# GpSimd multiplies one of three chunks of the gated product from fp32 integers; 18 instead of 8 identity transposes before the last maximum

## The edit

GpSimd takes chunk 1 of the product. ScalarE writes that chunk of `up`, and of `gate * sig`, as fp32 with a large constant added for rounding; GpSimd subtracts the constant from each, then multiplies them. VectorE multiplies chunks 0 and 2 only, reduces each, and reduces chunk 1 last. TensorE starts its transposes after two products of VectorE instead of three and runs 18 instead of 8. The first scale is made by the reciprocal alone, without a multiplication by 1.0; the counts waited for on `sc` go down by one everywhere.

```diff
+    POOLED = 1
+    up_pool = sb("up_pool", [128, B * S])
...
         pe.wait_ge(up_int, UNITS)
-        pe.wait_ge(o_done, FC)
-        keep_busy(pe, 8)
+        pe.wait_ge(o_done, FC - 1)
+        keep_busy(pe, 18)
         to_all(OUT)
         keep_busy(pe, 12)
...
-            act.activation(ints["up"][:, i // NTG, i % NTG * TG:(i % NTG + 1) * TG], ps[:, RING[k % len(RING)], :], ACT.Copy,
-                           scale=mul[:, UP:UP + 1]).then_inc(up_int, 1)
-        act.wait_ge(sc, 3 * GS + 3)
+            c, tokens = i // NTG, slice(i % NTG * TG, (i % NTG + 1) * TG)
+            if c == POOLED:
+                act.activation(up_pool[:, tokens], ps[:, RING[k % len(RING)], :], ACT.Identity, scale=mul[:, UP:UP + 1],
+                               bias=t["magic"][:, :]).then_inc(up_int, 1)
+            else:
+                act.activation(ints["up"][:, c, tokens], ps[:, RING[k % len(RING)], :], ACT.Copy, scale=mul[:, UP:UP + 1]).then_inc(up_int, 1)
+        act.wait_ge(sc, 3 * GS + 2)
         for c in range(1, FC):
+            if c == POOLED:
+                act.activation(prod[:, c, :], prod[:, c, :], ACT.Identity, scale=mul[:, GS:GS + 1], bias=t["magic"][:, :]).then_inc(gs_int[c], 1)
+                continue
             act.activation(ints["gs"][:, c, :], prod[:, c, :], ACT.Copy, scale=mul[:, GS:GS + 1]).then_inc(gs_int[c], 1)
...
+        pool.wait_ge(up_int, NTG * (POOLED + 1))
+        pool.tensor_scalar(up_pool[:, :], up_pool[:, :], -MAGIC, 1.0, ALU.add, ALU.mult).then_inc(whole, 1)
+        pool.wait_ge(gs_int[POOLED], 1)
+        pool.tensor_scalar(prod[:, POOLED, :], prod[:, POOLED, :], -MAGIC, 1.0, ALU.add, ALU.mult).then_inc(whole, 1)
+        pool.wait_ge(whole, 2)
+        pool.tensor_tensor(out_[:, POOLED, :], prod[:, POOLED, :], up_pool[:, :], ALU.mult).then_inc(o_pool, 1)
...
-            dve.wait_ge(sc, 3 * n + 1)
-            dve.reciprocal(inv[:, n:n + 1], step_[:, n:n + 1]).then_inc(sc, 1)
-            dve.wait_ge(sc, 3 * n + 2)
-            dve.tensor_scalar(mul[:, n:n + 1], inv[:, n:n + 1], unit[:, n:n + 1] if n != NORM else 1.0, None, ALU.mult).then_inc(sc, 1)
+            dve.wait_ge(sc, 3 * n + (n == NORM))
+            dve.reciprocal((mul if n == NORM else inv)[:, n:n + 1], step_[:, n:n + 1]).then_inc(sc, 1)
+            if n != NORM:
+                dve.wait_ge(sc, 3 * n + 1)
+                dve.tensor_scalar(mul[:, n:n + 1], inv[:, n:n + 1], unit[:, n:n + 1], None, ALU.mult).then_inc(sc, 1)
...
-        for c in range(FC):
+        for i, c in enumerate((0, 2)):
             dve.wait_ge(gs_int[c], 1)
             dve.wait_ge(up_int, NTG * (c + 1))
             dve.tensor_tensor(out_[:, c, :], ints["gs"][:, c, :], ints["up"][:, c, :], ALU.mult).then_inc(o_done, 1)
-            dve.wait_ge(o_done, c + 1)
+            dve.wait_ge(o_done, i + 1)
             partial(OUT, c, out_[:, c, :])
+        dve.wait_ge(o_pool, 1)
+        partial(OUT, POOLED, out_[:, POOLED, :])
```

More of the change, by code:

```diff
@@ L1439, in feed_forward @@
     gs_done, o_done, o_q0, o_q, o_int = (sem(n) for n in ("gs_done", "o_done", "o_q_first", "o_q", "o_int"))
+    whole, o_pool = sem("whole"), sem("o_by_pool")
     y_ready, y_done, y_stored = sem("y_ready"), sem("y_done"), sem("y_stored")
@@ L1509, in scalar @@
         nc.scalar.preload_act_table_set("sigmoid_and_others")
-        act.wait_ge(sc, 3 * NORM + 3)
+        act.wait_ge(sc, 3 * NORM + 2)
         for g in range(1, NTG):
@@ L1521, in scalar @@
             act.activation(sig_ints[:, c, :], sig[:, c, :], ACT.Copy, scale=65536.0).then_inc(sig_int, 1)
-        act.wait_ge(sc, 3 * UP + 3)
+        act.wait_ge(sc, 3 * UP + 2)
         for i in range(UNITS):
@@ L1525, in scalar @@
             act.wait_ge(mm_done, k + 1)
-            act.activation(ints["up"][:, i // NTG, i % NTG * TG:(i % NTG + 1) * TG], ps[:, RING[k % len(RING)], :], ACT.Copy,
-                           scale=mul[:, UP:UP + 1]).then_inc(up_int, 1)
-        act.wait_ge(sc, 3 * GS + 3)
+            c, tokens = i // NTG, slice(i % NTG * TG, (i % NTG + 1) * TG)
[5 more added lines that the diff above has]
+        act.wait_ge(sc, 3 * GS + 2)
         for c in range(1, FC):
+            if c == POOLED:
+                act.activation(prod[:, c, :], prod[:, c, :], ACT.Identity, scale=mul[:, GS:GS + 1], bias=t["magic"][:, :]).then_inc(gs_int[c], 1)
+                continue
             act.activation(ints["gs"][:, c, :], prod[:, c, :], ACT.Copy, scale=mul[:, GS:GS + 1]).then_inc(gs_int[c], 1)
-        act.wait_ge(sc, 3 * OUT + 3)
+        act.wait_ge(sc, 3 * OUT + 2)
         for b, n in CUTS[1:]:
@@ L1535, in gpsimd @@
     def gpsimd(pool):
-        pool.wait_ge(sc, 3 * GATE + 3)
+        pool.wait_ge(sc, 3 * GATE + 2)
         for c in range(1, FC):
             pool.tensor_scalar(ints["gate"][:, c, :], gate[:, c, :], mul[:, GATE:GATE + 1], 0.0, ALU.mult, ALU.add).then_inc(gate_int[c], 1)
+        pool.wait_ge(up_int, NTG * (POOLED + 1))
[4 more added lines that the diff above has]
+        pool.tensor_tensor(out_[:, POOLED, :], prod[:, POOLED, :], up_pool[:, :], ALU.mult).then_inc(o_pool, 1)
     def vector(dve):
@@ L1586, in vector @@
         over_all(NORM)
-        dve.wait_ge(sc, 3 * NORM + 3)
+        dve.wait_ge(sc, 3 * NORM + 2)
         dve.wait_ge(hT_ready, B)
@@ L1603, in vector @@
         over_all(GATE)
-        dve.wait_ge(sc, 3 * GATE + 3)
+        dve.wait_ge(sc, 3 * GATE + 2)
         dve.tensor_scalar(ints["gate"][:, 0, :], gate[:, 0, :], mul[:, GATE:GATE + 1], None, ALU.mult).then_inc(gate_int[0], 1)
@@ L1623, in vector @@
         over_all(GS)
-        dve.wait_ge(sc, 3 * GS + 3)
+        dve.wait_ge(sc, 3 * GS + 2)
         dve.tensor_scalar(ints["gs"][:, 0, :], prod[:, 0, :], mul[:, GS:GS + 1], None, ALU.mult).then_inc(gs_int[0], 1)
@@ L1638, in vector @@
         over_all(OUT)
-        dve.wait_ge(sc, 3 * OUT + 3)
+        dve.wait_ge(sc, 3 * OUT + 2)
         b, n = CUTS[0]
```

## What the kernel has to compute

```python
def act_qdq(x):                      # 16 bits, one scale for the whole tensor
    qmax = 2.0 ** (ACT_BITS - 1) - 1.0
    scale = jnp.maximum(jnp.max(jnp.abs(x)) / qmax, 1e-12)
    return jnp.clip(jnp.round(x / scale), -qmax - 1.0, qmax) * scale
x = act_qdq(x)
up = act_qdq(x @ lpbq_dequant(w_up).T)
gate = act_qdq(x @ lpbq_dequant(w_gate).T)
sig = fixed_qdq_u16(jax.nn.sigmoid(gate))
gate = act_qdq(gate * sig)
o = act_qdq(gate * up)
return o @ lpbq_dequant(w_down).T
```

## Baseline

| what | value |
|---|---|
| time, median of 3 (lowest to highest) | 377.92 us (376.96 to 378.16) |
| the profiled execution: its time, its span | 378.27 us, 376.5 us |
| busy over the span: PE, DVE, ACT, POOL | 80%, 79%, 66%, 46% |
| last piece of the chain of waits | DVE `h` L1647, from 373.76 for 0.48 us |
| down product (L1504) on the chain of waits | from 361.71 for 12.02 us, 96 matmul records |
| VectorE from 342 to 358 us | 16.0 us, no pause over 0.1 us |
| PE between 342 and 354 us | idle; granted clock 0.85, then 0.50 |
| first scale: step, reciprocal, multiply start at | 302.03, 302.22, 302.42 us; the next work at 302.61 |

### Profiler output for the unedited kernel

The page is one execution under the profiler, slowest core; times in us unless marked ns, Lnnn a source line. Parts: engine busy times, 40 slices in busy tenths (PEclk is TensorE's granted clock), DMA queues, the critical chain, the costliest instruction groups (busy, mean ns, idle before and its releaser), DMA issues.

```text
span 376.5 us, 9371 instructions
## 1 busy us (share of the span) xinstructions
PE 301.7 (80%) x3413; PEld 204.9 (54%) x3413; DVE 296.6 (79%) x649; ACT 250.2 (66%) x466; POOL 171.8 (46%) x175
## 2 busy tenths in 40 slices
PE   0747498887987987788998997999999899881197
PEld 0323266555656766566665665667676654330186
DVE  7756387987886858867688888988879578999973
ACT  1143969977998789984557766677777664956060
POOL 9143698999799699895003124182111302200000
PEclk9987659998997889986999999999999999997569
DMA  7545763654558375653223545343240000000003
GB/s 234 153 114 162 201 168 100 165 151 117 156 148 206 108 186 146 164 125 95 65 64 91 149 115 139 86 131 91 68 121 3 3 0 0 0 2 1 0 0 111
DMA packets 48845, 38.97 MB, mean 104 GB/s; under 512 B 36992, under 2 KB 41984, under 8 KB 48800
## 3 DMA queue, kind: packets, MB, share of 16 engines
q1 hardware_dynamic: 48800, 38.38, 37.9%
HBM read 28.15 MB, written 10.22 MB: 102 GB/s over the span
## 4 chain that ended last, share of the span: by engine, by line
PE 40%; DVE 23%; POOL 16%; issue 11%; ACT 7%; DMA 1%; POOLq 0%; DVEq 0%; SPq 0%; ACTq 0%
POOL S_score L977 9%; PE banks L1172 7%; POOL S_score L987 5%; PE banks L545 5%; PE banks L1184 4%; DVE F_part L1545 3%; PE banks L1488 3%; PE banks L1504 3%; PE banks L1155 3%; PE banks L1158 3%; DVE C_rowmax L1317 2%; PE banks L856 2%; DVE F_sig L1632 2%; DVE F_prod L1574 2%; PE banks L1196 2%
## 5 line engine op out<-in xcount | busy, mean ns | idle before, releaser
L977 POOL TENSOR_TENSOR S_score<-S_score,S_recip 128x768 f32<-128x768 f32 x32 | 58.1, 1817 | 10.7 <-ACT S_recip L933 9.2
L987 POOL TENSOR_SCALAR_AFFINE_SELECT S_score<-S_score 64x512 f32<-64x512 f32 x64 | 42.8, 669 | 6.9 <-POOL S_score L977 0.2
L1317 DVE TENSOR_REDUCE C_rowmax<-banks 128x4 f32<-128x512 f32 x64 | 43.7, 683 | 2.7 <-PE banks L1158 2.1
L1239 ACT ACTIVATE C_probT<-banks 128x512 f32<-128x512 f32 x64 | 38.2, 597 | 9.7 <-PE banks L1172 8.5
L1172 PE MATMUL banks<-early,S_recip 128*128 128x128 f32 x256 | 41.9, 286 | 0.4 <-ACT S_probT L940 0.3
L1231 ACT ACTIVATE S_recip<-banks,C_rowmax 128x128 f32<-128x128 f32 x64 | 23.6, 369 | 24.4 <-DVE S_recip L1326 24.3
L940 ACT ACTIVATE S_probT<-banks 128x768 f32<-128x768 f32 x32 | 26.4, 824 | 18.0 <-PE banks L856 17.9
L840 PE MATMUL banks<-S_krows,S_qrows 78*64 78x128 bf16 x768 | 31.3, 238 | 8.2 <-ACT S_score L926 6.0
L1009 DVE TENSOR_REDUCE banks<-S_score 128x4 f32<-128x512 f32 x32 | 22.1, 690 | 17.7 <-POOL S_score L987 17.7
L1326 DVE TENSOR_TENSOR S_recip<-C_rowmax,banks 128x384 f32<-128x384 f32 x64 | 35.0, 548 | 0.9
L840 PEld LDWEIGHTS banks<-S_krows,S_qrows 78*64 78x64 bf16 x768 | 26.0, 121 | 15.7 <-issue 8.9
(11 more groups left out here) (157 smaller groups left out, 691.3 us busy)
## 6 DMA issues: line engine op xcount, KB each, us to landing
S_krows<-rows_self SPq DMA_DIRECT2D x32, 288.0 KB
S_qrows<-rows_self SPq DMA_DIRECT2D x16, 288.0 KB
S_qrows<-rows_cross SPq DMA_DIRECT2D x16, 288.0 KB
S_krows<-rows_cross SPq DMA_DIRECT2D x16, 288.0 KB
rows_self<-P_self_part SPq DMA_DIRECT2D x32, 128.0 KB, 2.9
rows_cross<-P_cross_part SPq DMA_DIRECT2D x32, 128.0 KB, 3.8
x_sb<-in_x SPq DMA_DIRECT2D x4, 256.0 KB, 5.6
context<-in_ctxT SPq DMA_DIRECT2D x4, 256.0 KB, 5.3
```

What stands on the lines that cost most here:

```text
L977: pool.tensor_tensor(s, s, recip[:, n % 2, :, :, :], ALU.mult).then_inc(mul_done, 1)
L987: pool.affine_select(out=part, in_=part, compare_op=ALU.is_ge, fill=MASKED, base=0, pattern=[[0, 2 * PAIRS], [-1, HALF]], channel_multipli ...
L1239: act.activation(probT[n % 2][:, :, :], p_t[n % 2][:, :, :], ACT.Exp, scale=-1.0 / SQRT_HD).then_inc(exp_done, 1)
L1317: dve.tensor_reduce(rowmax[n % 2][:, :], p_s[n % 2][:, :, :], AX.X, ALU.max).then_inc(max_done, 1)
```

## On the chip

Change in run time: +0.32%.

The kernel became slower, by little: 378.72 us median of 22 executions against 377.8 us before, a ratio of 1.0032 with a 95% interval of 1.0018 to 1.0047, so 0.7 to 1.8 us more. The profiled execution took 378.0 us, its span is 376.2 us. A gain of 3.6 us was forecast.

The account below looks back on a forecast made before the run. VectorE was taken to bound the kernel where the change acts. Savings of 2.3 us (product), 0.2 us (first scale) and 1.1 us (clock) summed to 3.6 us, giving 374.3 us, range 373.3 to 376.4.

Parts of the forecast that it names:

- VectorE bounds this stretch, and a product taken from it is worth 2.3 us: From 344.4 to 358.0 us VectorE multiplies and reduces three chunks without pause; one of six operations less saves 2.3 us.
- GpSimd delivers at 352.4 us, a microsecond before VectorE needs the chunk, so the wait costs nothing: GpSimd's product of chunk 1 ends at 352.4 us, VectorE is free for it at 353.4; the wait costs nothing.
- the estimate of 4.85 us: GpSimd's product of 2048 elements, scaled by size from 1.82 us for 768, takes 4.85 us at worst.
- the strongest way to a slower kernel: GpSimd and VectorE slow each other on full chunks; product near 357.5 us, time 379.5 us; slower had a chance of 0.05.
- The price of GpSimd's pass, 2.5 us: GpSimd's subtraction of the constant from chunk 1 costs about 2.5 us, as its pass over 2048 elements did.
- The first scale loses 0.2 us: At the first scale one dependent operation goes, saving 0.2 us.
- The transposes bring the clock sooner, worth 1.1 us: TensorE's transposes begin at about 351.2 us, so the down product runs at full speed almost from the start: 1.1 us.
- The 8 us from the first transpose to the rise: TensorE's clock was assumed to rise again 8 us after work resumes with the transposes, before the down product.

Follow-up runs that it names:

- more transposes: The changed kernel with 26 transposes added before the spread of up's maximum, 100 after the next spread, 36 instead of 18 before the last maximum; 378.9 us, ratio 1.0034.

## Review

### Why the prediction was wrong

**The main cause: VectorE's product and GpSimd's product do not run side by side.** In the changed kernel VectorE's second product took 6.25 us instead of 2.29, and ended 2.15 us after GpSimd's 4.50 us product had ended. With GpSimd's product left out it took 2.28 us, and the last column of maxima came 3.96 us earlier (12.95 instead of 16.91 us after the quantisation of gate*sig begins; 15.28 before the change). With the product cut into four instructions VectorE waited only for the first, its product took 3.02 us, and GpSimd's four took 7.01 us. Of those four, three took 1.26 to 1.27 us and the one issued behind VectorE's product 3.33. So the engine that comes second waits for the other's whole instruction.

This is what the Trainium skill states, on the page "SBUF — State Buffer", section "SBUF: two separate sides": VectorE and GpSimd share a pair of ports to SBUF, the on-chip memory. The pair is locked and not divided: between a VectorE operation with two SBUF inputs and a GpSimd operation that reads SBUF, whichever starts first has it for its whole instruction, and the other stands still. The traces here agree, with 6.25 against 2.28 us; the ports themselves no trace shows. The same section's other case, a VectorE operation in a mode that uses both ports for one input, fits what stood in the trace of before (timeline, then the durations of GpSimd's two passes as ns least/median/greatest):

```profile
317.60 1.28 DVE L1605 TENSOR_SCALAR F_ints_gate<-F_raw_gate,F_mul 128x2048 int16<-128x2048 f32 x1
317.66 3.06 POOL L1538 TENSOR_SCALAR F_ints_gate<-F_raw_gate,F_mul 128x2048 int16<-128x2048 f32 x1 [17.11 <-DVE F_mul L1562]
```
```profile
L1538 POOL TENSOR_SCALAR F_ints_gate<-F_raw_gate,F_mul x2: 1967/2514/3062, 317.7 to 320.7; 128x2048 int16<-128x2048 f32 x2
```

GpSimd's two passes of the same form took 3.06 and 1.97 us, and the first began while VectorE's scaling of another chunk, with one tensor input, ran until 318.88. That pass took 1.28 us for 2048 elements, where a reduction of as many took 2.29; in which mode it ran no trace shows.

Point by point:

- *VectorE bounds this stretch, and a product taken from it is worth 2.3 us.* Right: with GpSimd's product left out the stretch from the quantisation of gate*sig to the last column of maxima fell from 15.28 to 12.95 us, by 2.33. It was given back with 3.96 us, for a net loss of 1.63 us. With that product left out the whole kernel took 375.04 us, 2.6 us less than before by its ratio (1.5 to 3.7): so much of the forecast 3.6 us came where nothing collided.
- *GpSimd delivers at 352.4 us, a microsecond before VectorE needs the chunk, so the wait costs nothing.* This is the step that failed: the wait was put at nothing and cost 3.96 us. GpSimd did end 4.50 us after it began, at 352.39; the estimate of 4.85 us was near. That the end came out to a tenth is luck: the subtraction took 3.39 us, held as it was, where 2.5 were reckoned, and an earlier start and the shorter product made up for it. But the step asked only when the chunk would be ready, and never whether VectorE's own product could run meanwhile. That the two engines slow each other was named as the strongest way to a slower kernel, with 379.5 us, and slower was given a chance of 0.05; the median was 378.72. But there GpSimd's product was to come late, near 357.5 us. It came at 352.39, and the one that came late was VectorE's own, so the nearness of 379.5 is in part luck. The price of GpSimd's pass, 2.5 us, was read as one duration: it was the mean of the two passes above, 1.97 and 3.06 us, and so hid the evidence that could have raised that chance.
- *The first scale loses 0.2 us.* Right: from the start of its reciprocal to the next work 0.39 us before (302.22 to 302.61) and 0.20 us after (301.80 to 302.00).
- *The transposes bring the clock sooner, worth 1.1 us.* Borne out in part: with 8 instead of 18 transposes the changed kernel took 380.24 instead of 378.7 us, and its down product 12.15 instead of 11.0 us. The size was taken from one trace whose clock rose late. Against that trace the first trace of the changed kernel gained 1.3 us with them, the faster spread of the maximum included; against a second trace of the same old code, whose down product took 11.29 us, it gained 0.6 us. The 8 us from the first transpose to the rise was not a constant: in the old code with 8 transposes it was 8.1 and 6.6 us, in the changed kernel with 8 it was 10.5 us, and with 18 it was 3.9 and 4.7 us. But 18 are no guarantee: with GpSimd's product left out they began at 351.56 us, near the forecast's 351.2, the clock rose 8.7 us later, and the down product took 11.27 us, which against 11.29 us in the second trace of the old code is no gain. Why it came late there no run shows.

**The sum.** Forecast: 2.3 + 0.2 + 1.1 = 3.6 us less. In the first pair of traces: 1.6 us lost at VectorE's products, 0.2 and 1.3 us gained, so 0.1 us more. Over two traces of the changed kernel the feed-forward part takes 73.8 and 74.4 us, over two of the old code 73.65 and 72.96 us (the second with an unused buffer added): on average 0.8 us more, where 0.7 to 1.8 us were measured. Two traces of each are few for that average.

**What stays open.** The feed-forward part does not account for all of the time. The table sets, for the kernels with new code, the change of the feed-forward part against the old code's average (73.3 us) beside the change of the time, worked out from the ratio, in microseconds:

| kernel | feed-forward part | time | not accounted for |
|---|---|---|---|
| changed (average of two traces) | +0.8 | +1.2 | 0.4 |
| GpSimd's product left out | -2.3 | -2.6 | -0.3 |
| in four pieces | -0.8 | +0.4 | 1.2 |
| VectorE makes all three products | -0.8 | +0.7 | 1.5 |
| 8 transposes | +1.9 | +2.7 | 0.7 |
| more transposes | +0.6 | +1.3 | 0.7 |

Each row but the first rests on one trace, and each time has an interval of 0.5 to 1.5 us to either side. The kernel before against itself gave 1.0001 (0.9977 to 1.0024), and with the new buffer alone 1.0012 (0.9987 to 1.0036), so an effect of where the buffers lie isn't excluded. With VectorE making all three products, only the shorter scale and the transposes are left of the change, and the time was 1.0019 of that of before (0.9998 to 1.0040), not less. Up to 1.5 us may thus lie outside the feed-forward part in the kernels with the new code. The attention part, whose instructions are the same, ended between 298.0 and 301.5 us in the traces compared, so single traces cannot show it. The cause was not found: that GpSimd's product costs 3.96 us is shown, the last 0.4 us or so of the net loss is not.

### What to carry to other kernels

Work moved to GpSimd to run beside VectorE must be priced on both engines: read what VectorE does at that time, and where it reads two tensors from SBUF, as here, expect it to stand still until the GpSimd instruction has ended, or the reverse, with nothing booked as a wait. Cutting GpSimd's instruction into four bounded VectorE's wait at 0.7 us, and the last column of maxima came after 15.09 us instead of 16.91. The sign in a profile is one form of instruction with two durations, so look at the least and the greatest, not at the mean, and at what the other engine did when the long one was issued. A gain that hangs on when TensorE's clock rises needs more than one trace, since the rise came at different delays in the same code (8.1 and 6.6 us).

### What the hardware showed that was not expected

- Which operations exclude each other: VectorE's product of two SBUF tensors (6.25 for 2.29 us) and GpSimd's subtraction beside VectorE's product (3.39 for 1.90 us) were held; VectorE's reduction of one SBUF tensor was not (2.29 us, with GpSimd busy through nearly all of it).
- GpSimd's product of 2048 fp32 elements on 128 partitions took 4.50 us, 1.96 times the 2.29 us that VectorE took from int16 operands. The Trainium skill's page "GPSIMD Engine Reference", section "Elementwise — side-by-side cycle accounting", measured 4497 and 2293 ns for an addition of two fp32 tensors of that size; the trace agrees.
- Transposes can come too early. With VectorE making all three products, the 18 transposes ended 2.9 us before TensorE spread the last maximum; the clock rose near 355.3 us and was at half again by 359, when TensorE took up its work. With GpSimd's product in four pieces the pause was 2.0 us, and the clock stayed at full.
